# Reordering GpSimd's work per expert tile, joining two exponentials and merging memsets in an SSM + mixture-of-experts layer

## The edit

On GpSimd, the low part moves from the head of the loop over tiles to its end, and is made one tile further on. VectorE makes that of tile 1 ahead of the gate. GpSimd so makes one more low part in all, of the tile past the last. On ScalarE, the exponential of ER moves from the start of group 3 to the start of group 2, behind that of EX, and one semaphore step stands for both. On VectorE, 32 memsets of 512 columns over RB become three over its parts INTRA, INJ and READ, and the second wait for the exponentials goes.

```diff
@@ GpSimd, loop over the tiles of group g @@
                 with pool.Fori(bounds[g], bounds[g + 1]) as i:
-                    low_part(i + 1)
                     pool.wait_ge(s_ysb, i + 2)
                     nc.gpsimd.tensor_tensor(YSB, YSB, b2p[:, :].rearrange("p (o d) -> p o d", o=1).broadcast_to([P, FH, D]),
                                             ALU.add).then_inc(s_yad, 1)
+                    low_part(i + 2)
@@ ScalarE, start of group 2 @@
                     nc.scalar.preload_act_table_set("natural_log_exp_and_others")
                     act.wait_ge(s_earg, 1)
-                    nc.scalar.activation(EX, EX, ACT.Exp).then_inc(s_eexp, 1)
-                if g == 3:
+                    nc.scalar.activation(EX, EX, ACT.Exp)
                     nc.scalar.activation(ER, ER, ACT.Exp).then_inc(s_eexp, 1)
@@ VectorE, ahead of the gate @@
                 split_low(k)
+
+            dve.wait_ge(s_ws, 2)
+            low_tile(1)
@@ VectorE, behind the gate @@
             ins.then_inc(s_earg, 1)
-            for n in range(2 * NTOK // CH):
-                V.memset(RB[:, n // (NTOK // CH), (n % (NTOK // CH)) * CH:(n % (NTOK // CH) + 1) * CH], 0.0)
+            V.memset(INTRA.rearrange("p g m -> p (g m)"), 0.0)
+            V.memset(INJ.rearrange("p g m -> p (g m)"), 0.0)
             V.memset(KP.rearrange("p b j -> p (b j)"), 0.0)
+            V.memset(READ.rearrange("p g m -> p (g m)"), 0.0)
@@ VectorE, ahead of IE @@
-            dve.wait_ge(s_eexp, 2)
```

## The program it belongs to

```python
# state-space branch, per channel h (256) and state s (16)
dt  = clip(mean(softplus(x @ W_dt.T + b_dt)), 0.001, 2.0)
A   = -softplus(A_raw)
A_d = exp(A * dt[:, None])
B_d = (A_d - 1.0) / (A + 1e-06) * B_ssm
# scan over time: new = A_d * carry + B_d * u_t;  y_t = sum_s new * C_ssm

# experts
h = mod(x_flat[:, :2].sum(axis=1).astype(int32), E)
sel = stack([h, mod(h + 1, E)], axis=1)
def step(acc, (e, W1e, b1e, W2e, b2e)):
    w = any(sel == e, axis=1) / 2
    y = maximum(x_flat @ W1e + b1e, 0.0) @ W2e + b2e
    return acc + w[:, None] * y
```

## Baseline

| what | value |
|---|---|
| measured time, median of 3 | 500.6 us |
| profiled execution, its own time | 500.6 us |
| span of its trace | 498.8 us |
| mean granted TensorE clock | 0.977 |
| TensorE matmul busy | 427.1 us (86%) |
| VectorE busy | 413.0 us (83%) |
| ScalarE busy | 319.6 us (64%) |
| GpSimd busy | 261.2 us (52%) |
| second expert products (L1300), busy | 138.6 us |
| GpSimd low parts (L526), busy and idle before | 31.7 us, 89.4 us |
| GpSimd bias adds (L551), busy and idle before | 35.2 us, 65.4 us |

### Profiler output for the unedited kernel

One profiled execution on the slowest core, in us unless ns is written; L12 is line 12 of the kernel. 1 busy time (PEld: TensorE's weight loads), 2 busy tenths in 40 slices (PEclk: granted clock), 3 DMA queues, 4 the chain that ended last, 5 costly groups with the idle time before them and its releaser, 6 DMA issues.

```text
span 498.8 us, 10858 instructions
## 1 busy us (share of the span) xinstructions
PE 427.1 (86%) x3455; PEld 374.6 (75%) x3455; DVE 413.0 (83%) x730; ACT 319.6 (64%) x818; POOL 261.2 (52%) x271
## 2 busy tenths in 40 slices
PE   1006999998799999999999999999999998699940
PEld 1005787886799999999999999999995554577730
DVE  5988899998699999999999999998003399669996
ACT  1393999999677777777556766766665665014471
POOL 3197777776322323222623437723224778888881
PEclk9999999999899999999999999999999999799995
DMA  9997455434211111111211214411115498834555
GB/s 238 277 402 247 147 171 173 147 127 126 92 32 42 42 42 41 33 42 42 79 42 42 73 53 125 117 43 42 42 32 147 121 232 192 192 47 79 116 112 141
DMA packets 84821, 56.51 MB, mean 113 GB/s; under 512 B 6162, under 2 KB 78906, under 8 KB 84794
## 3 DMA queue, kind: packets, MB, share of 16 engines
q1 hardware_dynamic: 75258, 47.27, 32.2%
q0 software_dynamic: 8576, 8.40, 8.1%
q10 hardware_dynamic: 960, 0.52, 0.4%
HBM read 27.99 MB, written 23.99 MB: 104 GB/s over the span
## 4 chain that ended last, share of the span: by engine, by line
PE 46%; DVE 17%; issue 10%; DMA 9%; POOL 9%; ACT 6%; POOLq 1%; SPq 1%; ACTq 0%; DVEq 0%
PE PS L1300 21%; DMA sorted_tokens<-RA,posi 6%; PE PS L1283 6%; POOL sorted_tokens L520 6%; PE PS L1285 6%; PE PS L1284 6%; DVE RC L1109 2%; ACT AR L711 2%; DVE FST L1138 2%; DMA RA<-in_L_attn_x_dram 2%; PE PS L1350 2%; PE PS L1365 2%; DVE RB L1163 2%; DVE RC L805 2%; DVE AR L1123 2%
## 5 line engine op out<-in xcount | busy, mean ns | idle before, releaser
L1300 PE MATMUL PS<-AR 128*128 128x128 f32 x1184 | 138.6, 275 | 1.3 <-ACT AR L711 1.3
L1300 PEld LDWEIGHTS PS<-AR 128*128 128x128 f32 x1184 | 135.3, 192 | 1.8 <-ACT AR L711 1.8
L711 ACT ACTIVATE AR<-PS,VC 128x256 f32<-128x256 f32 x296 | 112.4, 491 | 10.5 <-PE PS L1285 10.4
L1283 PE MATMUL PS<-XT,RR 128*128 128x256 f32 x296 | 86.6, 293 | 5.6 <-POOL XT L526 3.6
L1285 PE MATMUL PS<-XT,RR 128*128 128x256 f32 x296 | 83.4, 282 | 0.0
L1284 PE MATMUL PS<-XT,RR 128*128 128x256 f32 x296 | 83.2, 281 | 0.0
L526 POOL TENSOR_TENSOR XT<-XTF,XT 128x256 fp32r<-128x256 f32 x37 | 31.7, 856 | 89.4 <-ACT XT L682 89.1
L520 POOL DMA_INDIRECT sorted_tokens<-RA,posi x64 | 61.7, 964 | 21.3 <-issue 11.4
L551 POOL TENSOR_TENSOR AR<-AR,b2p 128x256 f32<-128x256 f32 x37 | 35.2, 951 | 65.4 <-ACT AR L720 65.4
L1283 PEld LDWEIGHTS PS<-XT,RR 128*128 128x128 f32 x296 | 56.3, 190 | 7.1 <-POOL XT L526 4.7
L720 ACT ACTIVATE AR<-PS 128x128 f32<-128x128 f32 x74 | 16.5, 275 | 68.3 <-PE PS L1300 68.3
(11 more groups left out here) (233 smaller groups left out, 900.8 us busy)
## 6 DMA issues: line engine op xcount, KB each, us to landing
sorted_tokens<-RC SPq DMA_DIRECT2D x8, 640.0 KB, 6.8
AR<-sorted_tokens SPq DMA_DIRECT2D x39, 128.0 KB, 2.1
sorted_outputs<-AR SPq DMA_DIRECT2D x37, 128.0 KB, 1.8
RA<-in_L_attn_x_dram SPq DMA_DIRECT2D x8, 512.0 KB, 7.7
AR<-RA SPq DMA_DIRECT2D x16, 256.0 KB, 2.4
normalised_tokens<-RA SPq DMA_DIRECT2D x16, 256.0 KB, 2.9
RB<-normalised_tokens SPq DMA_DIRECT2D x8, 512.0 KB, 6.7
out_dram<-RB SPq DMA_DIRECT2D x8, 512.0 KB, 3.2
```

Source lines behind the costliest of these rows:

```text
L711: nc.scalar.activation(HID[n][:, k, :], ps[2 * n + k // 2][:, (k % 2) * FT:(k % 2 + 1) * FT], ACT.Relu, bias=B1C[:, e, k:k + 1]).then_inc( ...
L1283: T.matmul(bank, W1h[slot][:, w], XT[:, 0:FT], start=True, stop=False)
L1300: ins = T.matmul(ps[5 + h][:, 0:D], HID[n][:, k, h * P:(h + 1) * P], W2S[slot][:, k, :], start=(n == 0 and k == 0), stop=(n == 1 and k == ...
```

## A guess before measuring

The prediction took TensorE to bound the expert stage at 6.60 us a tile, with gaps only at group starts and first tiles; 2.4 us of gains against 3.3 us of losses gave +0.9 us: 501.5 us, range 499.0 to 504.0.

## Timing with the edit

The kernel now needs 0.79% more time.

The changed kernel takes 504.33 us (median of 10 runs, 501.99 to 505.93) against 500.69 us before (median of 10, 499.11 to 501.11). The ratio is 1.0079, 95% interval 1.0062 to 1.0096: 0.8% slower, clear of the noise, but inside the band of 2% that counts as the same. Ratios here leave out executions that fell into a slower state of the chip and are not the quotients of the medians shown, from which they differ by less than 0.1%. The profiled execution has a span of 502.7 us, 3.9 us more than before.

What follows compares the result with a forecast made beforehand.

Steps and rivals of the forecast that it cites:

- case for the other side: Groups 4 to 6: late weights absorbed as ScalarE runs 1 us earlier; 2.4 us gains less 1.0, 499.0 us; faster: 0.22.
- Late weight split: Groups 4 to 6: split weights come about when or after TensorE needs them, costing another 1 us.
- Tile 1: TensorE's 2.44 us wait for GpSimd's low part shortens; VectorE is free at 131.3, so 0.9 us won.
- Group 1: Low part now precedes bias pair and weight split; TensorE had waited 0.98 us; 1.2 us won by the tile's interval.
- Group 4: Low part coming first, as at group 1, wins 0.3 us.
- The second exponential at group 2: Another 1.06 us exponential on ScalarE, which already held TensorE up, adds 1.0 us; its removal at group 3 frees slack.
- Late bias add and late load of W1: One-tile groups 3 to 5: bias add 1 to 2 us later delays store and group 5's W1 load: about 1.3 us.
- Memsets off the path: VectorE idles 24.65 us after its matrices, so merged memsets do not count; 0.54 us per 512 columns, unchanged when merged.
- The extra low part at the end: The additional low part at the end hides behind the last store.

## Afterwards

### Why the prediction was wrong

**The main cause.** The kernel went from 500.69 to 504.33 us. GpSimd's new order puts the low part of the next tile, which waits until ScalarE has placed that tile, ahead of the bias pair and the weight split (the subtraction that makes the low part of weights that the next group needs) at each group's start. Groups 3, 4 and 5 have one tile each. The splits made at the starts of groups 3 and 5 then come later than TensorE needs them for the second expert of the next group's tile: in the changed kernel TensorE waits 0.62 us at group 4 and 2.46 us at group 6, and its clock is 0.50 (1.2 GHz) from 319.4 to 322.6 us behind the second wait. Counted by how far the tiles fell back against the kernel before, these two places add 4.4 us (0.57 + 3.82), more than the 3.8 us that the change had won up to the end of group 1. With this reordering alone in the kernel before, the ratio was 1.0077 (1.0046 to 1.0109), against 1.0079 for the whole change. In the changed kernel, with the split merely moved ahead of the bias pair, the ratio fell to 1.0033 (1.0012 to 1.0054) and no wait for the split was left; with the old order back it was 1.003 (1.001 to 1.005). So moving the split removes more than half of the loss. With the split moved, the largest loss left in the trace is 2.35 us at group 3's tile, behind a bias add that took 4.79 us beside a long memset.

**The forecast.** 501.5 us was forecast, with 499.0 to 504.0 as the range and no change (within 2%) as the likeliest of the three outcomes; 504.33 us was measured, 0.3 us above the range, with a ratio that still counts as no change. The mechanism that weighed most was named, but its term was mis-sized, and several others were off. Both sides of the sum were too small: 2.4 us of gains and 3.3 us of losses stood in it, and the trace shows 3.8 us won up to tile 22 and 7.2 us lost from tile 23 to 29. That the forecast came within 3 us is in part luck, as the two errors have opposite signs. (The forecast's case for the other side, 2.4 us of gains less 1.0, gives 499.2 us by its own terms and not 499.0.)

- *Late weight split, said to cost 1 us over groups 4 to 6.* This is the step that failed. It measured 4.4 us: 3.1 us of waits, and the rest slow clock. At group 5's start GpSimd sat idle for 3.89 us until the tile was placed; the three bias operations and the split then took 4.2 us (315.27 to 319.45), the first two beside VectorE's copies, where at group 4's start the same four took 2.75 us (307.25 to 310.00) beside a VectorE transpose. That the copies slowed them was not tested. In both kernels ScalarE placed this tile late, since it waited about 1 us for the load of W1, so the time from the placed tile to TensorE's need was short. And the price of the wait was not the wait alone.
- *TensorE's clock, not in the sum at all.* At group 6, from the first product of the second expert to the start of the second products passed 3.1 us (319.51 to 322.65) at half clock. At full clock the same twelve products and two transposes take about 1.7 us, by products 0.12 us apart, so the clock alone cost some 1.4 us there. The Trainium skill, in "TensorE: Matmul & The Clock Gate", Part 1, states these two levels, 1.2 and 2.4 GHz, and that an idle engine falls to the lower; the trace agrees in its 0.50.
- *Tile 1, said to win 0.9 us.* It won 2.73 us: 1.3 us less wait (1.12 for 2.44) and the half-clock stretch of 3.2 us at 0.51 behind it gone. But with this part alone the kernel took 500.22 us, ratio 1.0000 (0.998 to 1.0019): the 2 us were lost again at group 1, where the low part stood behind bias pair and split. These took 6.10 us there for 4.37 us before, TensorE's wait grew from 0.98 to 1.91 us, and the clock fell to 0.57.
- *Group 1, said to win 1.2 us.* Right: 1.26 us. *Group 4, said to win 0.3 us*: it lost 0.57 us, as the split took the low part's place as the last to come.
- *The second exponential at group 2, said to cost 1.0 us.* Right where it stands, 0.95 us at tile 23, the first of group 2, and wrong for the end: with the reordering alone, and so without it, the kernel was as slow (1.0077). It delays tiles that then wait less for the split.
- *Late bias add and late load of W1, said to cost 1.3 us at group 5.* Wrong: ScalarE waited 1.03 us for that load, 1.10 before, and SyncE issued it at 305.83 us for 305.73. Group 5's bias add did come late, at 319.41 for 316.61. With the split moved ahead it came at 320.39, and the kernel was still faster, so what counts most is the split. The late bias add is not free, though: in that kernel tile 29 lost 1.12 us, 0.92 us of it in a wait for its tokens.
- *Memsets off the path.* Their own time is. But GpSimd's low part beside the last long one took 3.63 us and held tile 25, the tile of group 3, up by 1.76 us. With the small memset moved behind it, that low part took 0.73 us, and the kernel still took 504.32 us; in its trace a slow clock had taken 1.29 us one tile earlier. With the 32 short memsets back the ratio was 1.0064 (1.0043 to 1.0085). So the block was real, and no fall of the time from its removal was resolved.
- *The extra low part at the end, said to hide.* Right in its cost: 3.43 us behind at the last tile, 3.43 us behind at the scan. GpSimd makes 37 low parts in both kernels; the additional one is VectorE's, for tile 1.

Terms were added that do not add. The delays at groups 2 and 3 come ahead of the waits at groups 4 and 6, whose ends other engines set, so a part of them disappears in shorter waits. Four kernels with the new order and the split in its late place (the change; with 32 memsets; with the small memset moved; the reordering alone) reached tile 25 from 1.11 to 3.81 us ahead of the kernel before, and tile 27, the only tile of group 5, between 0.52 us ahead and 0.06 us behind it.

### What to carry to other kernels

When a loop is rotated on an in-order engine, look at what stands between two turns of the loop: the work at a group's start moves behind the rotated operation's wait, and groups with one turn have no slack to absorb that. Work that depends on little and is needed soon, here the weight split, belongs ahead of an operation that waits for another engine. Price a TensorE wait of two microseconds with the half-clock stretch that may follow it (1.4 us here), and do not simply add gains and losses that arise ahead of a later wait for another engine: the wait shrinks or grows by them.

### What the runs showed of the hardware that was not expected

- A GpSimd operation was held for nearly the whole of a VectorE memset of 4,096 columns, though memsets just as long let others pass. In three kernels (3.63, 4.33 and 4.79 us for operations that take 0.74) it ended 0.66 us after that memset, and in all three the next VectorE instruction was a cast into bf16. With a short memset between the two, the operation took 0.73 us. There it started 1.93 us into the memset, later than the others; but at the second long memset of the changed kernel, which a short memset follows, an operation started 0.15 us in and took its usual 0.46 us. This points to the instruction next in line claiming the access that the two engines share while the memset still runs; that was not measured directly. The Trainium skill, in "SBUF — State Buffer", section "SBUF: two separate sides", states that the port pair shared by VectorE and GpSimd is an exclusive lock, which one operation holds for its whole length while the other engine fully blocks. The trace agrees with the full block. It begins ahead of the record of the cast, which starts at 293.64 us where the held operation had started at 290.75.
- A VectorE memset of 8,192 columns has a record of 6.88 us with 1.66 us marked as idle before it (1.65 in one trace), together 8.54 us, and one of 4,096 columns 3.47 and 0.80 us, together 4.27 us; 32 of 512 columns took 17.24 us. The idle time marked "issue" before a long memset seems part of it: by 8.54 + 4.27 + 4.27 = 17.08 us, merging saved 0.2 us, not the 3.4 us that the busy times show.
- The clock did not answer a wait in the same way each time. Behind 1.81 us of wait at group 2 it stayed at 1.00 in the changed kernel, and was 0.64 and 0.69 from 284 to 288 us with the 32 memsets back and with the small memset moved; behind 2.47 us at group 6 it stayed at 1.00 with the 32 memsets back, where the changed kernel's fell after 2.46 us.
- GpSimd's operations took longer beside some VectorE work than beside other. The same three bias operations and split took 2.75 us beside a transpose, 4.2 us beside copies of 32 partitions and what followed them, and 6.10 us at group 1 beside `tensor_tensor` and similar operations. These are readings of the traces; no run changed the VectorE work alone.
